# Node stage of a graph network: where the top-32 selection and the feature addition are computed

**Profiler page.** How to read it: one execution, slowest core, us unless ns; L and a number is a source line. 1 busy time by engine, 2 the same in 40 slices (tenths; PEclk the granted TensorE clock), 3 DMA queues, 4 the chain that set the end, 5 groups by cost and what they waited for, 6 DMA issues and landing times.

```text
span 3768.5 us, 67738 instructions
## 1 busy us (share of the span) xinstructions
PE 2668.4 (71%) x10746; PEld 1699.5 (45%) x10747; DVE 3213.8 (85%) x13878; ACT 2115.4 (56%) x6198; POOL 2214.1 (59%) x1536
## 2 busy tenths in 40 slices
PE   2665766666788888886777777777777774666676
PEld 1224655555566666665333333333333333555554
DVE  8998788888888888885799999999999996656566
ACT  3993333333333333333677777777777765777777
POOL 0004876667777777777455555555555544656565
PEclk9997888888999999998888888888888887999988
DMA  9602566666555555555244444444444436777776
GB/s 349 241 0 56 90 129 147 147 147 126 101 101 101 102 100 100 100 100 114 106 157 159 158 157 156 156 156 156 156 156 158 158 134 204 253 245 245 250 243 214
DMA packets 307277, 576.89 MB, mean 153 GB/s; under 512 B 32005, under 2 KB 187944, under 8 KB 307214
## 3 DMA queue, kind: packets, MB, share of 16 engines
q1 hardware_dynamic: 211598, 419.86, 33.3%
q0 software_dynamic: 95616, 156.31, 21.3%
HBM read 317.16 MB, written 258.88 MB: 153 GB/s over the span
## 4 chain that ended last, share of the span: by engine, by line
DVE 47%; issue 22%; PE 13%; DMA 9%; POOL 4%; DVEq 3%; ACT 1%; POOLq 1%; ACTq 0%; SPq 0%
DVE zone_c L1153 12%; DVE best L1148 6%; DMA agg<-msg,sidx 4%; DMA w<-hs,gidx 4%; PE banks L1441 4%; PE banks L1539 4%; DVE zone_c L1187 3%; DVE zone_c L1160 3%; DVE zone_c L1037 2%; DVE zone_c L1041 2%; DVE zone_c L848 2%; PE banks L1384 2%; DVE zone_c L1039 2%; DVE zone_c L850 2%; DVE cross L937 2%
## 5 line engine op out<-in xcount | busy, mean ns | idle before, releaser
L1517 PE MATMUL banks<-w,hT 128*128 128x512 f32 x1568 | 836.3, 695 | 193.0 <-ACT hT L1304 193.0
L663 POOL DMA_INDIRECT agg<-msg,sidx x400 | 657.3, 1643 | 231.7 <-issue 114.4
L651 POOL DMA_INDIRECT rows_in<-in_x,gidx x400 | 436.0, 1090 | 435.7 <-DVE gidx L899 305.3
L1517 PEld LDWEIGHTS banks<-w,hT 128*128 128x128 f32 x1568 | 340.2, 223 | 633.3 <-issue 523.8
L1153 DVE MATCH_REPLACE8 zone_c<-best,zone_c 128x256 f32<-128x256 f32 x1568 | 624.3, 410 | 0.0
L1187 DVE SCALAR_TENSOR_TENSOR zone_c<-banks,rdeg,zone_c 128x256 f32 x784 | 379.4, 484 | 254.0 <-PE banks L1539 198.9
L1539 PE MATMUL banks<-w,zone_c 128*128 x1568 | 431.4, 432 | 223.3 <-POOLq L730 105.9
L1148 DVE MAX8 best<-zone_c 128x8 f32<-128x256 f32 x1568 | 548.5, 413 | 4.2
L707 POOL TENSOR_TENSOR zone_c<-msg,zone_c 128x1024 f32<-128x1024 f32 x98 | 232.7, 2374 | 513.2 <-ACT zone_c L1292 513.2
L722 POOL DMA_INDIRECT w<-hs,gidx x392 | 371.3, 947 | 240.8 <-DMA w<-hs,gidx 98.6
L1441 PE MATMUL banks<-w,hT 128*128 x1600 | 479.8, 427 | 18.5 <-issue 16.6
(11 more groups left out here) (227 smaller groups left out, 4994.6 us busy)
## 6 DMA issues: line engine op xcount, KB each, us to landing
out_rows<-zone_c SPq DMA_DIRECT2D x196, 512.0 KB, 2.6
agg<-bias SPq DMA_DIRECT2D x2, 25344.0 KB, 102.9
zone_c<-agg SPq DMA_DIRECT2D x98, 512.0 KB, 4.7
hs<-zone_c SPq DMA_DIRECT2D x98, 512.0 KB, 3.0
zone_c<-out_rows SPq DMA_DIRECT2D x98, 512.0 KB, 5.9
rows_in<-in_x SPq DMA_DIRECT2D x97, 512.0 KB, 3.8
keyrow<-key_rows SPq DMA_DIRECT2D x100, 320.0 KB, 3.8
zone_c<-bucket_rows SPq DMA_DIRECT2D x25, 512.0 KB
```

Source lines behind the costliest of these rows:

```text
L651: pool.indirect_dma_start(out=rows_in[p][:, j, :], out_offset=None, in_=x[:, :], in_offset=bass.IndirectOffsetOnAxis(ap=gidx[p][:, j:j + 1 ...
L663: pool.indirect_dma_start(out=agg[:, :], out_offset=bass.IndirectOffsetOnAxis(ap=sidx[p][:, j:j + 1], axis=0), in_=msg[p][:, j * D:(j + 1) ...
L1517: last = mm(bank[4 + j][:, :], hT[p][:, c, j * P:(j + 1) * P], w1[:, c, :], start=(c == 0), stop=(c == KC - 1))
```

**Old kernel.**

| | before |
|---|---|
| time, median of three runs | 3771.2 us |
| profiled execution, its own time | 3770.24 us |
| span of the profiled execution | 3768.5 us |
| VectorE busy over the span | 3213.8 us (85%) |
| TensorE busy (matmul) | 2668.4 us (71%) |
| ScalarE busy | 2115.4 us (56%) |
| GpSimd busy | 2214.1 us (59%) |
| mean granted TensorE clock | 0.889 |

**Task.**

```python
h = jnp.maximum(_layernorm(x, axis=-1), 0.0)
x = x + _L0_gnn_ref(h, edge_index, edge_type_8, weight, bias)   # relu(segment sum + bias)
h = jnp.maximum(_layernorm(x, axis=-1), 0.0)
# _L1_gnn_ref:
h_self = h @ W_self
h_neigh = h @ W_neigh
h_sparse = _maxk(h_neigh, 32)          # keeps the 32 largest of 256 in each row, zero elsewhere
summed = segment_sum(h_sparse[src], dst, n)
deg = segment_sum(1, dst, n)
x = x + h_self + summed / maximum(deg, 1)
```

**Modification.** The selection leaves VectorE. ScalarE gets a new part, `node_mask`, that turns `work` into a mask (one where `match_replace` wrote NEG, zero elsewhere) in two instructions of 128 x 512 per batch; GpSimd multiplies mask and `neigh` in two halves (`select`). GpSimd's addition of `x2` to the self product goes; TensorE adds `x2` in PSUM instead, with one more matmul against the unit matrix (256 columns) per tile. `work` gets a second buffer.

```diff
-NEG = -3.0e38
+NEG = -(2.0 ** 126)
...
-        work = view(zone_c, 10 * BD, [B, D])
+        work = [view(zone_c, 10 * BD, [B, D]),
+                view(w0[:, :, :, :].rearrange("p r c d -> p (r c d)"), 2 * STEPS1, [B, D])]
...
             def store_y(b, r, p):
-                sp.wait_ge(y_n, b + 1)
+                sp.wait_ge(self_n, b + 1)
...
             def store_top(b, r, p):
-                sp.wait_ge(top_n, b + 1)
+                sp.wait_ge(top_n, 2 * b + 2)
...
-            pipeline(sp, NB, (load_nodes, 0), (store_y, 3), (store_top, 4))
+            pipeline(sp, NB, (load_nodes, 0), (store_y, 3), (store_top, 5))
...
             def residual(b, r, p):
-                wait_from(pool, h_n, b - 1, b, 2)
+                wait_from(pool, mm_n, B * b - B, b, 2)
...
-            def add_self(b, r, p):
-                pool.wait_ge(self_n, b + 1)
-                pool.wait_ge(sum_n, b + 1)
-                nc.gpsimd.tensor_tensor(self_sb[p][:, :, :], msg[p][:, :].rearrange("p (j d) -> p j d", j=B),
-                                        self_sb[p][:, :, :], ALU.add).then_inc(y_n, 1)
-
-            pipeline(pool, NB, (relu_agg, 0), (residual, 0), (add_self, 2))
+            def select(b, r, p):
+                wait_from(pool, top_stored[p], 16 * r, b, 2)
+                for half in range(2):
+                    pool.wait_ge(mask_n, 2 * b + (half + 1))
+                    rows = slice(half * B // 2, (half + 1) * B // 2)
+                    nc.gpsimd.tensor_tensor(top[p][:, rows, :], work[p][:, rows, :], neigh[p][:, rows, :],
+                                            ALU.mult).then_inc(top_n, 1)
+
+            pipeline(pool, NB, (relu_agg, 0), (residual, 0), (select, 4))
...
                         if k == 0:
                             wait_alone(dve, neigh_n, b + 1)
+                            if not isinstance(b, int) or b:
+                                wait_alone(dve, topk_own, b * 4 * (TOPK // 8) + (half - 1))
...
                     for half in range(2):
+                        if k == 0 and half == 0 and (not isinstance(b, int) or b >= 2):
+                            wait_alone(dve, top_n, 2 * b - 2)
...
-                wait_from(dve, top_stored[p], 16 * r, b, 2)
-                for half in range(2):
-                    dve.wait_ge(topk_own, ready[half])
-                    for j in halves[half]:
-                        last = v.scalar_tensor_tensor(top[p][:, j, :], work[:, j, :], NEG, neigh[p][:, j, :],
-                                                      ALU.is_equal, ALU.mult)
-                last.then_inc(top_n, 1)
...
             def node_stats(b, r, p):
 
                 act.wait_ge(x2_done, b + 1)
-                wait_from(act, y_n, b - 1, b, 2)
                 for j in range(B):
-                    last = nc.scalar.activation(msg[p][:, j * D:(j + 1) * D], x2[p][:, j, :], ACT.Copy,
+                    last = nc.scalar.activation(act_junk[:, j, :], x2[p][:, j, :], ACT.Copy,
                                                 accum_out=total_n[p][:, j:j + 1])
...
             def node_neigh(b, r, p):
-                wait_from(act, top_n, b - 1, b, 2)
+                wait_from(act, top_n, 2 * b - 2, b, 2)
...
+            def node_mask(b, r, p):
+
+                for half in range(2):
+                    act.wait_ge(topk_own, b * 4 * (TOPK // 8) + (4 * (TOPK // 8) - 1 + half))
+                    rows = slice(half * B // 2, (half + 1) * B // 2)
+                    nc.scalar.activation(work[p][:, rows, :], work[p][:, rows, :], ACT.Relu, bias=minus_one[:, 0:1],
+                                         scale=2.0 / NEG).then_inc(mask_n, 1)
+
+            pipeline(act, NB, (node_front, 1), (node_self, 2), (node_neigh, 2), (node_turned, 1), (node_stats, 0),
+                     (node_mask, 3))
...
             def node_product(b, r, p):
                 pe.wait_ge(hT_n, b + 1)
                 wait_from(pe, neigh_n, b, b, 1)
                 for j in range(B):
                     for c in range(KC):
-                        last = mm(bank[4 + j][:, :], hT[p][:, c, j * P:(j + 1) * P], w1[:, c, :],
-                                  start=(c == 0), stop=(c == KC - 1))
+                        mm(bank[4 + j][:, :], hT[p][:, c, j * P:(j + 1) * P], w1[:, c, :],
+                           start=(c == 0), stop=False)
+                    last = mm(bank[4 + j][:, D:2 * D], ident[:, :], x2[p][:, j, :], start=False, stop=True)
                     last.then_inc(mm_n, 1)
```

More of the change, by code:

```diff
@@ L180, in graph_layers @@
         never = sb("never", [P, B])
+        minus_one = sb("minus_one", [P, 1])
         bias2 = sb("bias2", [P, 2, D])
@@ L423, in graph_layers @@
         topk_own = sem("topk_own")
+        mask_n = sem("mask_n")
         top_n = sem("top_n")
-        y_n = sem("y_n")
         y_stored = pair("y_stored")
@@ L633, in _ @@
             nc.gpsimd.memset(never[:, :], NEVER)
+            nc.gpsimd.memset(minus_one[:, :], -1.0)
             for q in range(2):
@@ L1147, in node_top @@
                         for j in halves[half]:
-                            last = v.max(best[:, j, :], (work if k else neigh[p])[:, j, :])
+                            last = v.max(best[:, j, :], (work if k else neigh)[p][:, j, :])
                         ready[half] = steps.mark(last)
                     for half in range(2):
+                        if k == 0 and half == 0 and (not isinstance(b, int) or b >= 2):
+                            wait_alone(dve, top_n, 2 * b - 2)
                         wait_alone(dve, topk_own, ready[half])
                         for j in halves[half]:
-                            last = v.match_replace(work[:, j, :], best[:, j, :],
-                                                   (work if k else neigh[p])[:, j, :], NEG)
+                            last = v.match_replace(work[p][:, j, :], best[:, j, :],
+                                                   (work if k else neigh)[p][:, j, :], NEG)
                         ready[half] = steps.mark(last)
-                wait_from(dve, top_stored[p], 16 * r, b, 2)
-                for half in range(2):
-                    dve.wait_ge(topk_own, ready[half])
-                    for j in halves[half]:
-                        last = v.scalar_tensor_tensor(top[p][:, j, :], work[:, j, :], NEG, neigh[p][:, j, :],
-                                                      ALU.is_equal, ALU.mult)
-                last.then_inc(top_n, 1)
             pipeline(dve, NB, (node_front, 0), (node_top, 2))
@@ L1305, in node_turned @@
                 last.then_inc(hT_n, 1)
-            pipeline(act, NB, (node_front, 1), (node_self, 2), (node_neigh, 2), (node_turned, 1), (node_stats, 0))
+            def node_mask(b, r, p):
[6 more added lines that the diff above has]
+                     (node_mask, 3))
             node_over(act)
```

**Effect.** The kernel now needs 12.1% more time.

The changed kernel takes 4222.16 us (median of eight runs, 4212.99 to 4228.44) against 3762.14 us for the kernel before in the same comparison: ratio 1.1213, 95% interval 1.1196 to 1.1231. It is 460 us slower. The profiled execution took 4222.64 us, with a span of 4220.9 us and a mean granted clock of 0.865.

A forecast was written before the change was run, and what follows sets the result against it. VectorE was taken to bound the node stage; without the selection a batch falls from 13.33 to about 11.9 us, but product plus copies hold it near 12.2: 98 x 1.15 = 113 us saved, predicted 3658 us, range 3625 to 3712.

The forecast's parts named there:

- GpSimd trades one pass for another of the same size: GpSimd in the node stage: one pass goes and another of the same size comes.
- the term of 3.3 us from one product to the next: TensorE between products: at least 3.3 us from one product's end to the next, mostly ScalarE's copies, which stay.
- the 12.2 forecast for a batch: Node stage batch: product 8.9 plus gap 3.3 us, 12.2 us, perhaps 11.8 where copies start at once.
- the forecast 8.9: TensorE's product at full clock: eight matmuls 7.13 us, four added ones 1.8, together 8.9 us.
- The strongest way to a slower kernel: TensorE: low clock on every product, at least 11.7 us plus 2.9 of copies, near 3890 us; slower by over 0.2%: 0.05.
- every second product of before at about 9.9 us: TensorE before: every second product about 9.9 us at lower clock; if continued, batches alternate about 12 and 14.5 us.
- VectorE was the limit: Node stage before: VectorE bounds it, busy 397.59 of 400 us, with 13.33 us per batch.
- the selection's 1.49 us per batch: VectorE: the selection costs 1.49 us of every batch; without it a batch falls to about 11.9 us.
- a busier TensorE would hold the clock better: TensorE's granted clock: expected to hold better with more work, giving a batch of about 12.2 us.
- two per batch 1.4 in place of 1.3: ScalarE: two masks of 128 x 512 add about 1.3 us per batch, making 10.8 of 11.9 us.

**Why the prediction was wrong.**

The forecast was 3658 us, 113 us faster; the kernel became 460 us slower.

**The main cause.** The change closed a ring of waits through GpSimd's in-order list. TensorE now reads `x2`, so the residual that overwrites it waits for the whole product of two batches ago. The selection stands behind the residual on GpSimd, and ScalarE's copy of the neighbour half waits for a selection. So one product could not begin until the residual (2.38 us), the selection (2.51) and two copies by ScalarE (neighbour half 1.20, turned tiles 1.12) had followed the one before it: 7.27 us from product to product, and 18.2 us per batch where it had been 13.33. With the selection alone moved ahead of the residual, all work kept, the kernel took 3704.47 us; with the residual's wait for the product moved to a copy of `x2` that ScalarE makes for TensorE, 3708.2 us. Either link opened gives back over 510 us. With the matmul against the unit matrix and the residual's wait kept, but the selection left on VectorE, the kernel took 3761.41 us against 3764.45 before the change: there the wait costs nothing.

**The step that failed** was the one that put GpSimd aside with "GpSimd trades one pass for another of the same size". By busy time that was right: 2.51 us for the selection, 2.37 for the addition it replaced, and 7.6 us of 18.2 in all. But what a pass waits for, and what waits for it, had changed, and the sum has no term for that. These are the rows of the kernel before, 2400 to 2800 us (residual, addition, ScalarE's copy of `x2`, ScalarE's copy of the neighbour half):

```profile
L701 POOL TENSOR_TENSOR zone_c<-rows_in,zone_c 128x1024 f32<-128x1024 f32 x30 | 71.8, 2393 | 2.5
...
L707 POOL TENSOR_TENSOR zone_c<-msg,zone_c 128x1024 f32<-128x1024 f32 x30 | 71.2, 2374 | 152.8 <-ACT zone_c L1292 152.8
...
L1270 ACT ACTIVATE msg<-zone_c 128x256 f32<-128x256 f32 x120 | 48.4, 404 | 13.3 <-POOL zone_c L707 13.3
...
L1298 ACT COPY zone_c<-banks 128x256 f32<-128x256 f32 x120 | 36.3, 402 | 0.0
```

Before, the residual waited 2.5 us in 400, ScalarE's copy of the neighbour half not at all, and only ScalarE's copy of `x2` waited for the addition, 13.3 us. After, the residual waited 236.9 us for the product, and the copy of the neighbour half 101.7 us for the selection behind it. The same step shows in the term of 3.3 us from one product to the next, "most of it ScalarE's copies, which stay". It became 7.27 us, because residual and selection came in between. Of the 5.9 us between the 12.2 forecast for a batch and the 18.1 of one round in the trace, 4.0 are this gap, and 2.0 the product, 10.87 us in place of the forecast 8.9.

**The strongest way to a slower kernel** named a low clock on every product, 14.6 us per batch and 3890 us. The clock did fall, to 0.79 in the stretch read, from 0.87. In that round the first 4.2 us of the product ran at 0.52, close to the lower level (1.2 GHz), the rest at 1.00, and the product took 10.87 us where it takes 8.86 at full clock: 2.0 us of the batch. But the clock fell with TensorE waiting about 6.4 us ahead of every product, and it came back to 0.93 and 0.94 when either link was opened, with the same matmuls. It is a consequence of the ring that lengthens it, not its cause. This reckoning also took every second product of before at about 9.9 us; three of them, one after another, took 8.82, 9.59 and 9.87.

**What held.** VectorE was the limit, and the selection's 1.49 us per batch was about the right price to take off it: VectorE's busy time per batch went from 13.25 us to 11.82 in the kernel of 3645.75 us that is told below. The unit matrix was free where VectorE is the limit: with that half of the change alone the kernel took 3761.41 us against 3764.45. That a busier TensorE would hold the clock better held once the ring was open (0.93 and 0.94, from 0.87). A mask took 0.71 to 0.72 us, two per batch 1.4 in place of 1.3. A product at full clock took 8.86 us (2502.88 to 2511.74 in the kernel with the selection moved ahead, granted clock 1.00), forecast 8.9.

**What would still have been missed with the ring open.** VectorE's small product of two tensors (128 x 4) went from 0.16 to 1.08 us per batch, because GpSimd's product of two tensors began just ahead of it (by 0.07 us): 98 x 0.92 = 90 us of VectorE's time, of which 59 us came back when it was avoided. With one wait that lets the small product go first, the kernel took 3645.75 us against 3765.39, 12.1 us per batch where 12.2 had been forecast. That is the gain that the prediction summed, in a kernel that differs from the changed one by an order and a wait. The agreement is in part luck: the 12.2 us were summed along product and copies, and it is not shown that this path, and not VectorE with 11.8 us of work, sets the 12.1. The Trainium skill has this collision in "SBUF — State Buffer", section "Who interferes with whom": a VectorE instruction with two inputs in SBUF contends with a GpSimd instruction that reads SBUF, and the order of issue decides which of them is blocked. The trace agrees: the small product, the later one, ended within 0.03 us of the first half of GpSimd's selection.

**What to carry to other kernels.**

When work moves to another engine, don't only add up that engine's busy time: write down what each part of its in-order list now waits for, and follow the parts behind it to who waits for them, until the path ends or comes back to where it began. If it comes back within one batch, the sum of its pieces is the time of a batch, however idle every engine looks. Order an engine's list so that what frees a buffer for others stands ahead of what waits long, and look for short two-input VectorE instructions that would start beside a long GpSimd one.

**What was not expected of the hardware.**

A VectorE instruction of 128 x 4 elements showed as busy for 1.08 us on average when GpSimd's product of two tensors began just ahead of it, against 0.162 when it ran first. The blocked time counts as busy, so VectorE at 398 of 400 us, in the kernel with the selection moved ahead, looked like an engine full of work; only the mean of one line, 1080 ns for four columns, gave it away. `max`, which reads one tensor, was not held off: in the kernel where the small product goes first, it began 0.08 us after GpSimd's selection and four took 1.41 us, and its mean of 412 ns over that stretch is the 413 ns of the kernel before.
